# Weight pieces issued by ScalarE, with new orders of work and new PSUM banks, in an attention and feed-forward kernel

**Trace summary.** One profiled execution on the slowest core, in us unless ns is written; L12 is line 12 of the kernel. 1 busy time (PEld: TensorE's weight loads), 2 busy tenths in 40 slices (PEclk: granted clock), 3 DMA queues, 4 the chain that ended last, 5 costly groups with the idle time before them and its releaser, 6 DMA issues.

```text
span 254.0 us, 6045 instructions; the slowest of 8 cores (250.1 to 254.0 us)
## 1 busy us (share of the span) xinstructions
PE 208.5 (82%) x1504; PEld 99.2 (39%) x1504; DVE 187.2 (74%) x347; ACT 164.0 (65%) x285; POOL 92.3 (36%) x79
## 2 busy tenths in 40 slices
PE   0744795889798875969999798999999889999864
PEld 0231141322222221324543222455645778756631
DVE  2488979876999898699998999756633987625541
ACT  0059404356898986688999676686686378634960
POOL 8300025340633994099122799001523400420000
PEclk9996579559999998699999999999999999999999
DMA  6977793256756499320673000032003213133111
GB/s 121 289 218 201 209 185 93 58 132 146 251 140 170 159 256 227 115 87 25 236 219 114 3 1 1 14 87 72 3 12 96 67 49 99 43 88 98 45 43 41
DMA packets 23345, 28.66 MB, mean 113 GB/s; under 512 B 2416, under 2 KB 17296, under 8 KB 23312
## 3 DMA queue, kind: packets, MB, share of 16 engines
q1 hardware_dynamic: 23312, 28.28, 40.5%
HBM read 15.52 MB, written 1.05 MB: 65 GB/s over the span
## 4 chain that ended last, share of the span: by engine, by line
PE 48%; DVE 20%; issue 16%; ACT 5%; DMA 4%; SPq 4%; DVEq 1%; POOL 1%; ACTq 0%; POOLq 0%
PE ring L578 10%; PE ring L526 9%; PE ring L539 8%; PE ring L502 8%; DVE maxima L1492 7%; PE ring L631 3%; PE ring L481 3%; PE ring L609 2%; DMA c_in<-in_ctx 2%; DMA stacks<-part 2%; SPq L316 2%; PE ring L587 2%; DVE xn L1541 1%; SPq L303 1%; ACT q_head L1160 1%
## 5 line engine op out<-in xcount | busy, mean ns | idle before, releaser
L1071 ACT ACTIVATE probs<-ring 128x512 f32<-128x512 f32 x128 | 72.3, 600 | 27.1 <-PE ring L526 25.9
L1492 DVE TENSOR_REDUCE maxima<-ring 128x1 bf16<-128x512 f32 x128 | 81.6, 680 | 9.3 <-PE ring L502 8.7
L502 PE MATMUL ring<-part,q_head 128*128 128x512 bf16 x128 | 53.1, 431 | 13.0 <-DVE maxima L1492 6.3
L526 PE MATMUL ring<-stacks 97*128 97x512 bf16 x128 | 51.0, 401 | 8.7 <-DVE maxima L1492 4.0
L539 PE MATMUL ring<-probs,v_ext 128*17 128x512 f32 x256 | 35.0, 620 | 0.6 <-ACT probs L1071 0.3
L502 PEld LDWEIGHTS ring<-part,q_head 128*128 128x128 bf16 x128 | 12.9, 102 | 48.1 <-issue 45.9
L526 PEld LDWEIGHTS ring<-stacks 97*128 97x128 bf16 x128 | 12.7, 99 | 36.2 <-issue 34.1
L1897 POOL TENSOR_TENSOR stage_b<-stage_b,c_in 128x512 f32<-128x512 f32 x8 | 10.2, 1286 | 26.2 <-DVE c_in L1595 26.2
L578 PE MATMUL ring<-xqT,wg 128*128 128x128 bf16 x256 | 18.7, 219 | 0.2 <-issue 0.2
L1897 POOL TENSOR_TENSOR stage_a<-stage_a,c_in 128x512 f32<-128x512 f32 x8 | 10.2, 1281 | 23.2 <-DVE c_in L1595 23.2
L1595 DVE SCALAR_TENSOR_TENSOR c_in<-c_in,ring 128x512 f32<-128x512 f32 x16 | 10.7, 682 | 10.0 <-PE ring L578 8.9
(11 more groups left out here) (116 smaller groups left out, 340.3 us busy)
## 6 DMA issues: line engine op xcount, KB each, us to landing
stacks<-part SPq DMA_DIRECT2D x48, 128.0 KB, 2.5
stage_a<-in_wg_t SPq DMA_DIRECT2D x8, 512.0 KB, 8.6
stage_b<-in_wu_t SPq DMA_DIRECT2D x8, 512.0 KB, 5.4
stage_a<-in_wd_t SPq DMA_DIRECT2D x8, 512.0 KB, 5.1
stage_b<-stage_b SPq DMA_DIRECT2D x32, 64.0 KB
stage_a<-stage_a SPq DMA_DIRECT2D x32, 64.0 KB
x_in<-in_x SPq DMA_DIRECT2D x4, 256.0 KB, 6.3
c_in<-in_ctx SPq DMA_DIRECT2D x4, 256.0 KB, 4.3
```

The costliest lines, as they stand in the source:

```text
L502: end(f"s{n}", b, pe.matmul(bank(f"s{n}", b)[:, :], q_head[:, h, 128 * c:128 * (c + 1)], part0[:, 1 + b % 2, :], start=True, stop=True))
L526: end(f"e{n}", b, pe.matmul(bank(f"e{n}", b)[:, :], k_stack[b % 2][0:STACK + 1, h, 128 * c:128 * (c + 1)], q_stack[b % 2][0:STACK + 1, h, ...
L1071: free(f"e{n}", b, act.activation(probs[:, n % 8, :], bank(f"e{n}", b)[:, :], ACT.Exp, scale=SCALE))
L1492: free(f"s{n}", b, dve.reduce_max(maxima[:, b % 2, c, h:h + 1], bank(f"s{n}", b)[:, :], AXX))
```

**Old kernel.**

- time, median of 3 runs: 255.68 us (255.44 to 255.95)
- the profiled execution: its own time: 255.55 us
- span of its slowest core (all: 250.1 to 254.0 us): 254.0 us
- PE busy: 208.5 us (82%), 1504 matmuls
- DVE busy: 187.2 us (74%)
- ACT busy: 164.0 us (65%)
- POOL busy: 92.3 us (36%)
- DMA: 28.66 MB, mean 113 GB/s

**Reference program.**

```python
def reference(x, ctx_2048, Wq, bq, Wk, bk, Wv, bv, Wo, bo, w_gate, w_up, w_down):
    # x, ctx: (32, 128, 512) f32; W*: (128, 128); w_gate, w_up: (2048, 512); w_down: (512, 2048)
    x = x + xattn(layernorm(x), ctx_2048, Wq, bq, Wk, bk, Wv, bv, Wo, bo)
    return x + ffn(layernorm(x), w_gate, w_up, w_down)

def xattn(x, c, ...):                       # channels are projected, the 512 places attend
    q, k, v = Wq x + bq, Wk c + bk, Wv c + bv        # 8 heads of 16 channels
    q, k = rope(q, 8), rope(k, 8)                    # the first 8 channels of each head
    p = softmax(q k^T / 4)
    return Wo (p v) + bo

def ffn(x, ...):
    gate, up = bitlinear(x, w_gate), bitlinear(x, w_up)
    return bitlinear(fwht(silu(gate) * up), w_down)  # fwht: normalized Walsh-Hadamard over 2048

def bitlinear(x, w):                        # act_quant: 8 bits by the row's absmax
    return act_quant(x) @ weight_quant(w).T # weight_quant: ternary by mean(abs(w))
```

**Modification.** The 24 weight DMAs leave SP's stream and are written into ACT's stream, the first four at its start, after two waits for first loads. The wait of each piece for the piece three before it is gone; the constant `IN_FLIGHT` becomes 4 and nothing reads it: what is in flight follows from where ACT's order puts each issue. All other waits of the data (`w_in`, `round_done`) are as before. Every engine's order is new. The late constants are loaded ahead of x(3) and x(2). PE begins `scores(0, 0)` after `score_max(0, 20)` and no longer after `score_max(0, 31)`, and begins batch 0's `gate_up` after `scores(2, 2)`, where it stood after `score_max(2, 20)`. ACT does `v_out(0)` and `v_out(1)` first. `rest(0)` moves from DVE to POOL. The 24 clipping pieces were 8 on DVE, 4 on ACT and 12 on POOL and are now 10, 5 and 9. `RING` deals the 8 banks anew. The core of the diff:

```diff
 
 PIECES = 8
 PIECE = HC * INTER // PIECES
-IN_FLIGHT = 3
+IN_FLIGHT = 4
...
-NORM1 = (0, 1, 2, 3)
-RSTD1 = (0, 1, 2, 3)
-SIN = ((1, 1), (1, 0), (2, 0), (2, 1), (3, 1), (3, 0))
-TANH = ((0, 0), (0, 1), (0, 3), (0, 2), (1, 1), (1, 0), (1, 2), (1, 3), (2, 0), (2, 1), (2, 2), (2, 3), (3, 0), (3, 1), (3, 2), (3, 3))
...
+NORM1 = (0, 1, 3, 2)
+RSTD1 = (0, 1, 3, 2)
+SIN = ((1, 1), (1, 0), (2, 1), (2, 0), (3, 1), (3, 0))
...
+        def load_weight(engine, i, j):
+
+            src, n = ((wg_t, HC), (wu_t, HC), (wd_t, IC))[i]
+            if i == 2:
+                hold(engine, round_done[0], j + 1)
+            if i < 2:
+                src = src[128 * (j // 2):128 * (j // 2 + 1), PIECE * (j % 2):PIECE * (j % 2 + 1)]
+                engine.dma_start(raw_piece(i, j), src).then_inc(w_in[i][j], 16)
+            else:
+                src = src[256 * j:256 * (j + 1), :].rearrange("(c p) n -> p c n", p=128)
+                engine.dma_start(raw_piece(i, j).rearrange("p (c n) -> p c n", n=T), src).then_inc(w_in[i][j], 16)
+
...
-            def load_weight(i, j):
-
-                src, n = ((wg_t, HC), (wu_t, HC), (wd_t, IC))[i]
-                if i == 2:
-                    hold(sp, round_done[0], j + 1)
-                before = PIECES * i + j - IN_FLIGHT
-                if before >= 0:
-                    hold(sp, w_in[before // PIECES][before % PIECES], 16)
...
+            load_x(0)
             load_consts(0)
-            load_x(0)
+            load_c(0)
             load_consts(1)
-            load_c(0)
+            load_c(1)
             load_x(1)
-            load_c(1)
+            load_consts(2)
             load_x(3)
             load_x(2)
-            load_consts(2)
-            for n in range(0, 3):
-                load_weight(0, n)
+            for n in range(2, 4):
+                load_c(n)
             stack_part(0, 0, 1)
             stack_part(0, 0, 0)
-            load_c(3)
-            for n in range(0, 2):
-                stack_part(0, 1, n)
-            load_c(2)
+            stack_part(0, 1, 1)
+            for n in range(1, 3):
+                stack_part(0, n, 0)
             shift(1)
-            for n in range(0, 2):
-                stack_part(0, 2, n)
-            for n in range(3, 6):
-                load_weight(0, n)
+            stack_part(0, 2, 1)
             stack_max(0, 0)
             stack_part(1, 0, 1)
+            mask(1, 3)
+            mask(1, 2)
+            mask(1, 5)
             mask(1, 0)
-            mask(1, 3)
-            for n in range(1, 3):
-                mask(1, n)
-            for n in range(4, 7):
...
-            score_max(0, 0)
             bias_product()
-            score_max(0, 1)
-            project(1, "q")
-            for n in range(2, 15):
-                score_max(0, n)
-            project(3, "k")
-            score_max(0, 15)
-            project_v(3)
-            score_max(0, 16)
-            max_transpose(0, 0)
-            for n in range(17, 20):
+            for n in range(0, 3):
                 score_max(0, n)
             project(2, "k")
+            score_max(0, 3)
+            project_v(2)
+            project(1, "q")
+            for n in range(4, 18):
+                score_max(0, n)
+            max_transpose(0, 0)
+            score_max(0, 18)
+            project(3, "k")
+            score_max(0, 19)
+            project_v(3)
             score_max(0, 20)
+            scores(0, 0)
+            for n in range(21, 23):
+                score_max(0, n)
+            scores(0, 1)
+            for n in range(23, 25):
+                score_max(0, n)
+            scores(0, 2)
+            score_max(0, 25)
+            scores(0, 3)
+            for n in range(26, 28):
+                score_max(0, n)
+            weight_sum(0)
+            scores(0, 4)
+            score_max(0, 28)
+            scores(0, 5)
+            score_max(0, 29)
+            scores(0, 6)
+            score_max(0, 30)
+            weigh(0, 0)
+            score_max(0, 31)
+            scores(0, 7)
             project(2, "q")
-            for n in range(21, 28):
-                score_max(0, n)
-            project_v(2)
-            for n in range(28, 32):
-                score_max(0, n)
-            for n in range(0, 2):
-                scores(0, n)
...
+            def load_weight_act(i, j):
+
+                if i == j == 0:
+
+                    hold(act, c_loaded[0], 16)
+                    hold(act, table_in, 16)
+                load_weight(act, i, j)
 
...
+            for n in range(0, 4):
+                load_weight_act(0, n)
+            for n in range(0, 2):
+                v_out(n)
             first_k(0)
+            mask_q(0, 0)
             first_q(0)
-            for n in range(0, 5):
+            for n in range(1, 7):
                 mask_q(0, n)
             second(0)
+            abs_piece(0, 1)
+            abs_piece(0, 0)
+            abs_piece(0, 2)
+            mask_q(0, 7)
+            load_weight_act(0, 4)
+            abs_piece(0, 3)
             for n in range(5, 8):
-                mask_q(0, n)
-            for n in range(0, 2):
-                v_out(n)
-            for n in range(0, 3):
-                abs_piece(0, n)
+                load_weight_act(0, n)
+            abs_piece(0, 4)
+            load_weight_act(1, 0)
             max_out(0, 0)
+            abs_piece(0, 5)
+            load_weight_act(1, 1)
+            abs_piece(0, 6)
             first_k(1)
             first_q(1)
-            abs_piece(0, 3)
+            for n in range(0, 2):
+                exps(0, n)
+            abs_piece(0, 7)
+            for n in range(2, 4):
+                exps(0, n)
             second(1)
             for n in range(4, 6):
-                abs_piece(0, n)
-            exps(0, 0)
+                exps(0, n)
+            abs_piece(1, 0)
+            exps(0, 6)
+            abs_piece(1, 1)
+            exps(0, 7)
+            load_weight_act(1, 2)
             max_out(0, 1)
-            for n in range(1, 9):
-                exps(0, n)
-            first_k(2)
+            for n in range(3, 6):
+                load_weight_act(1, n)
+            exps(0, 8)
+            ternary_act(0, 3)
             exps(0, 9)
-            first_q(2)
-            for n in range(10, 13):
-                exps(0, n)
-            second(2)
+            abs_piece(1, 2)
+            exps(0, 10)
+            ternary_act(0, 6)
+            exps(0, 11)
...
             norm1(1)
-            rest_dve(0)
+            rope_sin(1, 1)
+            for n in range(0, 3):
+                reduce_scores(0, n)
             norm1_apply(1)
-            rope_sin(1, 1)
-            for n in range(0, 2):
+            reduce_scores(0, 3)
+            norm1(3)
...
+            rstd1(0)
+            ones_row(1)
+            rstd1(1)
+            rest_pool(0)
+            rstd1(3)
+            rstd1(2)
             turn(1)
             rest_pool(1)
             third_pool(1)
-            rstd1(3)
+            for n in range(0, 8):
+                round_piece(0, n)
             turn(2)
             rest_pool(2)
             third_pool(2)
             turn(3)
-            for n in range(0, 8):
-                round_piece(0, n)
-            ternary_pool(0, 2)
...
```

More of the change, by code:

```diff
@@ L376, in _ @@
+            stack_part(1, 0, 0)
             stack_part(1, 1, 1)
             shift(2)
[L378 to L386, removed]
-            for n in range(0, 2):
[L388 to L391, removed]
@@ L409, in _ @@
-            for n in range(1, 3):
-                stack_part(2, n, 0)
-            stack_part(2, 2, 1)
-            for n in range(0, 2):
-                mask(3, n)
-            load_weight(2, 1)
+            for n in range(2, 5):
+                mask(2, n)
+            mask(2, 1)
+            mask(2, 5)
+            mask(2, 0)
+            mask(2, 6)
+            shift(3)
+            mask(2, 7)
+            stack_max(1, 0)
+            stack_part(2, 2, 0)
+            stack_max(1, 1)
+            stack_part(2, 2, 1)
@@ L448, in _ @@
             regroup(2, 1)
-            for n in range(0, 4):
-                regroup(3, n)
-            for n in range(0, 4):
+            store(0)
+            regroup(3, 0)
+            regroup(3, 2)
+            regroup(3, 1)
+            regroup(3, 3)
+            for n in range(1, 4):
                 store(n)
@@ L671, in _ @@
-            score_max(1, 3)
-            scores(0, 6)
-            weigh(0, 0)
-            score_max(1, 4)
-            scores(0, 7)
-            project(3, "q")
             scores(0, 8)
-            score_max(1, 5)
-            weigh(0, 1)
+            for n in range(3, 5):
+                score_max(1, n)
             scores(0, 9)
-            score_max(1, 6)
-            for n in range(10, 12):
-                scores(0, n)
-            for n in range(7, 9):
+            for n in range(5, 7):
+                score_max(1, n)
@@ L685, in _ @@
+            scores(0, 10)
+            for n in range(7, 10):
```

(299 more changed lines are left out.)

873 lines of the change are left out of this document (355 added, 518 removed), and 52 rows, old and new, of the table RING.

**After the run.** The kernel now needs 0.75% more time.

| | before | changed |
|---|---|---|
| time, median of 20 runs | 255.31 us (254.5 to 256.04) | 258.22 us (255.28 to 261.93) |
| profiled execution: its own time | 255.55 us | 258.04 us |
| span of its slowest core (all cores) | 254.0 us (250.1 to 254.0) | 256.5 us (247.8 to 256.5) |
| PE, DVE, ACT, POOL busy | 208.5, 187.2, 164.0, 92.3 us | 211.2, 188.5, 166.7, 91.5 us |

The ratio to the kernel before is 1.0075, 95% interval 1.0056 to 1.0095: slower, by less than 1%.

What follows compares the result with a forecast made beforehand. The prediction took PE's idle holes before 160 us, mostly between 15 and 60 us, as the bound. Holes filled -5, better clock -1, ACT's issues +2 sum to -4: 255.7 becomes 251.7 us, range 246.5 to 259.

Steps and rivals of the forecast that it cites:

- What bounds the kernel: Whole kernel: PE has almost no holes after 160 us, so the end comes earlier only if earlier holes are filled.
- a gain of 1 us for a better clock: PE's matmuls: some would run at a better granted clock, taking about 1 us off the time.
- The exact scores can run 10 to 11 us earlier: First exact score on PE: could run at about 41 us instead of 51.8 us, and the exponentials with it.
- The holes get filled, 5 us: PE's idle time from 15 to 60 us: a third to a half of 12.6 us regained, taken as 5 us.
- 24 issues put 14 us on ACT, and 2 us reach the end: Weight issues on ACT, 0.6 us each: some dozen between 60 and 100 us delay exponentials, adding about 2 us.
- strongest way to slower: ACT from 60 to 100 us: 7 us of issues make it the limit, holding PE up; 259 us, slower given 0.28.
- The last batches are only shuffled: nothing: Last batches, at the kernel's end: their work is only reordered, so no gain was counted.

**Why the prediction was wrong.**

The prediction gave 251.7 us (246.5 to 259) and 0.64 for faster; the kernel took 258.22 us for 255.31, which is inside the range, but slower and not faster.

**What bounds the kernel.** The prediction said that the end can move only if the holes of PE (its idle time) ahead of 160 us are filled. The early ones were not: on the mean of the eight cores PE is idle 13.2 us between 15 and 60 us (12.7 before) and 12.9 us from 60 to 120 us (10.6 before). Later it is idle less, so that over the whole span it is 44.0 us for 46.3. What grew is PE's busy time, 209.0 us for 205.4: in the slowest cores the matmuls from 60 to 120 us ran at a granted clock of 0.83 where it was 0.94. The prediction had booked a gain of 1 us for a better clock, and that failed too.

**"The exact scores can run 10 to 11 us earlier"** was right in kind and too large: the first exponential came 6.8 us earlier on the mean of the cores. **"The holes get filled, 5 us"** is the step that failed. The lead was gone by the 32nd exponential, which came 6.0 us late. The sum had no term for the landing of small transfers, although the change takes away the wait of each weight piece for the piece three before it and puts the pieces on a queue of their own. Where the rotation's shift of 128 KB is issued, 2 to 4 pieces are now in flight, for none or one before. It lands in 7.9 us for 2.5 in the slowest cores, context 2 in 6.2 to 9.3 us for 2.8 to 5.6, and POOL alone waits 16.7 us for the shifts, for 3.9.

**The main cause** of the slowdown is the weight traffic that is now in flight beside the path: bursts of up to four pieces of 512 KB. With only half the bytes in each piece, and every issue and order kept, the changed kernel took 248.9 us, 2.6% faster than the kernel before; the kernel before with the same halving took 256.6 us, 0.4% slower for the fill of the other halves. So with half the bytes in the way the change as a whole is worth 7.7 us. The new orders also need the transfers sooner: the old order had 15 us between the issue of the row of maxima and the first exact score, the new one 4 us. With the old orders, the issues moved to ACT and the wait taken away, the kernel took 261.8 us and the first shift 7.9 to 11.6 us to land; so this part of the change costs some 6 us there.

**The loss has two parts that no run separates.** One is the late landing of small transfers, by which the 32nd exponential is 6.0 us late. The other is a multiplication of DVE at about 98 us, which took 2.2 to 4.1 us on all eight cores of the changed kernel beside POOL's rounding and clipping of weight pieces, and 0.4 to 1.3 us with half the bytes. In a run that only doubled the number of ACT's issues, at all bytes, it was short (0.4 to 1.2 us) on four cores, whose last final addition came at 245.0 us, and long (3.5 to 4.2 us) on the other four, at 250.6 us; the kernel before has it at 248.5. So this instruction marks some 5 us on a core, and whether a core meets it is a matter of timing: it was long where it began at most 0.7 us ahead of POOL's clipping, or later, and short where it began 1.4 us or more ahead. How much of the 9.3 us that the halving gained goes this way and how much by the landings stays open. The new orders with the weight pieces still on SP's queue and held to three in flight, which would tell whether they gain without the moved issues, were not run either.

On the first part the Trainium skill, "DMA: Bandwidth & Descriptors", section "Queues, rings and completion order", says that each DMA engine takes turns between the queues for which it has work, a packet at a time, and its section "Issuing engines are not separate DMA queues" says that transfers from ScalarE and SyncE run on the same 16 engines and interleave. By that rule a second queue does not keep the large transfers out of a small one's way, and the trace agrees: 2.5 us to landing with no piece in flight at most issues, 7.9 with two to four.

**"24 issues put 14 us on ACT, and 2 us reach the end"** was a wrong term. The 24 issues took 11.5 us of ACT's sequencer (mean of the cores), but it issues while the engine computes: doubling the number of issues, to 19.5 us, moved the median by 0.4 us. A stall of 2.9 us was seen with the old orders, where three pieces were issued in a row; on the slowest core of the changed kernel ACT waited 0.3 us for its own issuing. The prediction's strongest way to slower, ACT as the limit at 259 us, gave nearly the right time for a reason that does not hold: ACT was busy 28.6 of 40 us from 60 to 100 us, less than before. That its number came close is luck.

**"The last batches are only shuffled: nothing"** missed a gain: from the last exponential to the last final addition it is 51.9 us for 56.4. Part of this is feed-forward work that now stands ahead of the last exponential, which came 5.9 us later. Of the 2.9 us in the medians, about 1 us is in the mean of the cores' spans (253.0 us for 251.9) or in the last final addition (+1.4 us); the rest is that the slowest of eight lies further out, about 3.8 us above the mean for 1.7. With half the bytes it was 1.9 us above the mean.

What was not settled: two tries to win the loss back at full bytes gained nothing (batch 2's projections later on PE: 258.2 us; weight issues spread over ACT's order: 258.2 us). In the second the row of maxima took 6.3 us to land behind three pieces. Whether the volume fits anywhere in the new order is open.

**What to carry to other kernels.**

Before a bulk load is moved to a queue of its own, list the small transfers that the path waits for and give them the landing time they would have beside the bulk load, not the one of the old trace; a wait that throttled the load was part of the schedule. An order that starts a stage earlier spends the slack of the transfers before it, so the two changes have to be priced together. Time the same instruction on every core, too: where it is short on some and long on others within one run, their ends show its price. And a DMA placed behind an activation in ScalarE's program goes out when the sequencer gets there, which can be microseconds before the activation runs.

**What the runs showed of the hardware that I had not expected.**

ACT's sequencer ran up to 5 us ahead of its activations: with the old orders and the issues on ACT, three issues went out between 21.1 and 22.6 us, and the activation that stands just before them in the program began at 26.79 us.

With the old orders, ACT's queue and two more waits, three of four runs had one core that took 9 to 12 us longer than the slowest of the others. In the profiled one that core lost 12 us at one instruction. DVE's clipping of a piece, 0.4 to 1.2 us elsewhere, took 12.22 us while POOL rounded 8 pieces and clipped 5, 13 instructions without a gap (timeline, core 3):

```profile
79.58 8.77 POOL L1949 TENSOR_SCALAR wg<-stage_a,w_inv 128x1024 int16<-128x1024 f32 x8
...
81.44 12.22 DVE L254 TENSOR_SCALAR wg<-wg 128x1024 bf16<-128x1024 int16 x1
...
88.33 5.05 POOL L254 TENSOR_SCALAR wg<-wg 128x1024 bf16<-128x1024 int16 x5
93.58 1.87 DVE L1554 TENSOR_REDUCE maxima<-ring 128x1 bf16<-128x512 f32 x3
```

DVE is free again as POOL's run of instructions ends. The Trainium skill, "SBUF — State Buffer", section "SBUF: two separate sides", says that VectorE and GpSimd share a pair of ports, and that whoever comes first holds it for its whole instruction while the other is blocked; of VectorE's instructions it names those in a two-port mode and those with two inputs in SBUF. The trace agrees in that DVE was held beside POOL, and shows more: the blocked instruction did not get in between 13 instructions in a row. That these ports are the reason was not tested by a run. A shorter case is in the changed kernel, where a multiplication on DVE (0.4 us where nothing holds it) took 4.07 us beside POOL's clipping and rounding:

```profile
98.01 4.07 DVE L1544 TENSOR_TENSOR mixed<-turned_pv,inv_sum 128x256 f32<-128x256 f32 x1
98.58 1.03 POOL L252 TENSOR_SCALAR wu<-wu 128x1024 bf16<-128x1024 int16 x1
99.60 2.21 POOL L1929 TENSOR_SCALAR wu<-stage_b,w_inv 128x1024 int16<-128x1024 f32 x2
```

PE was held by it (changed kernel, the same core):

```profile
103.04 0.58 PE L477 MATMUL ring<-part,q_head 128*128 128x512 bf16 x1 [3.05 <-DVE maxima L1525]
```

The multiplication ends 0.27 us after POOL's last rounding (99.60 + 2.21 us). Overlap with POOL alone does not hold it. On the 13 cores where it took up to 1.3 us (the changed kernel's orders, with half the bytes or with all) it began while POOL was rounding, 1.4 us and more ahead of POOL's clipping, and on the 19 where it took 1.9 us and more it began at most 0.7 us ahead of it, or later. Whether a core loses these 2 to 4 us hangs on a microsecond in the arrival of the two engines.
